# A 64-expert router product regrouped: sixteen float32 products of 64 columns become eight rounded-float32 products of 512 columns

## The edit

The two parts of the router are laid side by side as one stationary side of 128 columns, and y, in its two rounded parts, streams past it 512 tokens wide. That gives the products of both router parts with both parts of y, as a transposed result of 128 rows (64 for the high part of the router, 64 for the low). ScalarE copies it out of PSUM, four transposes turn it, and VectorE adds the two halves in one reduction. The split of y is made in chunk 5 instead of at the end, so that the router product can take it; the buffers of the x columns and of the y columns become two pairs that alternate from block to block, and a turn of the loop holds two blocks. The pieces of the expert selection are dealt out to other chunks.

```diff
-        rt = sb("router_t", [P, KC, E])
+        rt = sb("router_hl", [P, KC, 2 * E], F32R)
...
-            xt = [sb("xt_h", [P, KC, TB], F32R), sb("xt_l", [P, KC, TB], F32R)]
+            cols = [[sb(f"cols{n}_h", [P, KC, TB], F32R), sb(f"cols{n}_l", [P, KC, TB], F32R)] for n in range(2)]
             yt = sb("yt", [P, KC, TB])
-            yp = [sb("y_h", [P, KC, TB], F32R), sb("y_l", [P, KC, TB], F32R)]
+            lt = sb("lt", [P, TB])
...
-                def route(q):
+                def route(q, v):
+
+                    pe.wait_ge(dve_yl, KC * (q + 1))
                     pe.wait_ge(act_yrow, TT * q + 3)
+                    for k in range(KC):
+                        for b in range(2):
+                            last = nc.tensor.matmul(misc[1][:], rt[:, k, :], cols[v][b][:, k, :],
+                                                    start=(k == b == 0), stop=(k == KC - 1 and b == 1))
+                    last.then_inc(pe_lt, 1)
+
+                def turn_logits(q):
+                    pe.wait_ge(act_yrow, TT * q + TT)
+                    pe.wait_ge(act_lt, q + 1)
                     for t in range(TT):
-                        for k in range(KC):
-                            last = nc.tensor.matmul(misc[1][:, t * E:(t + 1) * E], yt[:, k, t * P:(t + 1) * P], rt[:, k, :],
-                                                    start=(k == 0), stop=(k == KC - 1))
+                        last = nc.tensor.transpose(misc[0][:, t * P:(t + 1) * P], lt[:, t * P:(t + 1) * P], ident[:])
                     last.then_inc(pe_lg, 1)
...
-                        if c == (3 if prep else 2):
+                        if c == 3:
                             ranks(i, prep)
+                        if prep and c == NCH - 1:
+                            route(i + 1, 1 - v)
                         if c:
                             down(i, c - 1)
...
-                        if prep and c == 7:
-                            route(i + 1)
+                        if prep and c == NCH - 1:
+                            turn_logits(i + 1)
...
-                with pe.Fori(1, NBLK - 1) as i:
-                    body(i, True)
-                body(NBLK - 1, False)
+                with pe.Fori(0, NBLK // 2 - 1) as g:
+                    body(2 * g + 1, True, 1)
+                    body(2 * g + 2, True, 0)
+                body(NBLK - 1, False, 1)
...
+                def logits_out(q):
+                    act.wait_ge(pe_lt, q + 1)
+                    if some(q):
+                        act.wait_ge(pe_lg, q)
+                    nc.scalar.copy(lt[:], misc[1][:]).then_inc(act_lt, 1)
...
+                        if prep and c == 5:
+                            y_high(i + 1, 1 - v)
...
                     if prep:
-                        y_high(i + 1)
+                        logits_out(i + 1)
                         scores(i + 1)
...
+                def logits(q):
+                    dve.wait_ge(pe_lg, q + 1)
+                    if some(q):
+                        dve.wait_ge(act_sc, q)
+                    nc.vector.tensor_reduce(lg[:], misc[0][:].rearrange("p (t b e) -> p t e b", t=TT, b=2), AX_X,
+                                            ALU.add).then_inc(dve_lg, 1)
...
-                pieces_of = {0: 2, 1: 1, 3: 1, 4: 1, 5: 2, 6: 2}
-                pieces_of_last = {0: 3, 2: 2, 3: 2, 4: 2}
+                pieces_of = {0: 1, 1: 1, 2: 1, 3: 1, 4: 2, 5: 1, 6: 2}
+                pieces_of_last = {0: 2, 1: 1, 3: 3, 4: 3}
```

More of the change, by code:

```diff
@@ L255, in _ @@
                 dve.wait_ge(turned, 2)
-                nc.vector.tensor_copy(rt[:].rearrange("p k e -> p (k e)"), bank[3][:, 0:KC * E]).then_inc(copied, 1)
+                rt_full = bank[3][:, 0:KC * E].rearrange("p (k e) -> p k e", e=E)
+                nc.vector.tensor_copy(rt[:, :, 0:E], rt_full).then_inc(copied, 1)
+                dve.wait_ge(copied, 2)
+                sub_exact(nc, rt[:, :, E:2 * E], rt_full, rt[:, :, 0:E])
                 dve.wait_ge(st_mm, 1)
@@ L302, in build @@
             mask = sb("mask", [P, TT, E], BF16)
-            wn = sb("wn", [P, TT, E])
+            wn, lg = sbi, t1
             sl = sb("sl", [P, TT, E])
@@ L324, in build @@
             act_yh, dve_yl = sem("act_yh"), sem("dve_yl")
-            pe_lg, act_sc, dve_sc = sem("pe_lg"), sem("act_sc"), sem("dve_sc")
+            pe_lt, act_lt, pe_lg, dve_lg = sem("pe_lt"), sem("act_lt"), sem("pe_lg"), sem("dve_lg")
+            act_sc, dve_sc = sem("act_sc"), sem("dve_sc")
             pe_g, act_sg, pe_u, dve_h = sem("pe_g"), sem("act_sg"), sem("pe_u"), sem("dve_h")
@@ L424, in turn_x @@
                         if not first:
-                            if some(TT * q):
-                                pe.wait_ge(act_yrow, TT * q)
+                            pe.wait_ge(dve_lg, q)
                     elif k == 1:
                         if not first:
-                            if some(q):
-                                pe.wait_ge(act_sc, q)
+                            pe.wait_ge(act_lt, q)
                     else:
@@ L435, in turn_x, with make_y @@
                     last.then_inc(pe_tx, 1)
-                def make_y(q, m, first):
+                def make_y(q, m, first, v):
+                    xt = cols[v]
                     if m == 0:
@@ L470, in ranks @@
                     else:
-                        pe.wait_ge(act_yrow, TT * NBLK)
+                        pe.wait_ge(dve_lg, NBLK)
                     pe.wait_ge(dve_mask, i + 1)
@@ L477, in ranks, with gate @@
                     last.then_inc(pe_rank, 1)
-                def gate(i, c):
+                def gate(i, c, yp):
                     if c == 0:
@@ L485, in gate, with up @@
                              range(KC)).then_inc(pe_g, 1)
-                def up(i, c):
+                def up(i, c, yp):
                     if some(NCH * i + c):
@@ L503, in down, with body @@
                     last.then_inc(pe_d, 1)
-                def body(i, prep):
+                def body(i, prep, v):
                     for c in range(NCH):
-                        gate(i, c)
-                        up(i, c)
-                        if c == (3 if prep else 2):
+                        gate(i, c, cols[v])
+                        up(i, c, cols[v])
+                        if c == 3:
                             ranks(i, prep)
+                        if prep and c == NCH - 1:
+                            route(i + 1, 1 - v)
                         if c:
@@ L516, in body @@
                         if prep and c in (3, 4):
-                            make_y(i + 1, 2 * (c - 3), False)
-                            make_y(i + 1, 2 * (c - 3) + 1, False)
+                            make_y(i + 1, 2 * (c - 3), False, 1 - v)
+                            make_y(i + 1, 2 * (c - 3) + 1, False, 1 - v)
                         if prep and c in (5, 6):
@@ L528, in _, with x_high @@
                 for m in range(KC):
-                    make_y(0, m, True)
+                    make_y(0, m, True, 0)
                 for t in range(TT):
                     turn_y(0, t)
-                route(0)
-                body(0, True)
-                with pe.Fori(1, NBLK - 1) as i:
-                    body(i, True)
-                body(NBLK - 1, False)
+                route(0, 0)
+                turn_logits(0)
+                body(0, True, 0)
+                with pe.Fori(0, NBLK // 2 - 1) as g:
+                    body(2 * g + 1, True, 1)
+                    body(2 * g + 2, True, 0)
+                body(NBLK - 1, False, 1)
             @blk.scalar
             def _(act):
-                def x_high(q, k):
+                def x_high(q, k, v):
                     act.wait_ge(pe_tx, KC * q + k + 1)
@@ L543, in x_high @@
                         act.wait_ge(dve_cur, q + 1)
-                        if some(KC * q):
-                            act.wait_ge(pe_y, KC * q)
-                    nc.scalar.activation(xt[0][:, k, :], misc[k % 2][:], ACT.Copy, scale=cur[:, k:k + 1]).then_inc(act_xth, 1)
+                        if some(NCH * (q - 1)):
+                            act.wait_ge(pe_u, NCH * (q - 1))
+                    nc.scalar.activation(cols[v][0][:, k, :], misc[k % 2][:], ACT.Copy, scale=cur[:, k:k + 1]).then_inc(act_xth, 1)
                 def y_scale(q, m):
@@ L550, in y_scale @@
                     if m == 0:
-                        if some(q):
-                            act.wait_ge(pe_lg, q)
                         if some(KC * q):
@@ L562, in y_row, with y_high @@
                     nc.scalar.copy(yrow[:, t % 2, :], misc[(t + 1) % 2][:]).then_inc(act_yrow, 1)
-                def y_high(q):
+                def y_high(q, v):
                     act.wait_ge(dve_y, KC * (q + 1))
-                    if some(NCH * q):
-                        act.wait_ge(pe_u, NCH * q)
+                    act.wait_ge(pe_y, KC * (q + 1))
                     for k in range(KC):
```

(53 more changed lines are left out.)

## The program it belongs to

```python
# conditioned linear layer: 8 x 1024 tokens of 512 channels
styles = w @ (affine_w * gain).T + affine_b
y = jnp.einsum('blc,oc->blo', x * styles[:, None, :], weight) * dcoefs[:, None, :]
y = jnp.clip(y + bias, -256.0, 256.0)
# shared expert, width 1024
shared = jax.nn.silu(xf @ sh_gate_w) * (xf @ sh_up_w) @ sh_down_w
# router: 64 experts in 8 groups, the best 4 groups, the best 8 experts
scores = jax.nn.sigmoid(xf @ router_w.T)
sb = scores + e_bias
...
# routed experts, width 256, weighted and added
g = jax.lax.ragged_dot(sorted_x, gate_w, group_sizes)
u = jax.lax.ragged_dot(sorted_x, up_w, group_sizes)
o = jax.lax.ragged_dot(jax.nn.silu(g) * u, down_w, group_sizes)
x = x + shared + routed        # xf is y with batch and length merged
```

## The kernel as it stood

| what | value |
|---|---|
| time, median of 3 runs (lowest to highest) | 4456.83 us (4451.37 to 4459.96) |
| span of the profiled execution (its own time is not listed apart) | 4399.4 us |
| TensorE busy over the span | 4019.9 us, 91% |
| VectorE, ScalarE, GpSimd busy | 37%, 32%, 45% |
| mean granted clock of TensorE | 0.947 |
| TensorE busy from 100 to 1500 us (inside the dense stage) | 1209.75 us of 1400, clock 0.90 |
| TensorE busy from 1900 to 4400 us (second stage) | 2416.64 us of 2500, clock 0.99 |

### Its profile

How to read it: one execution, slowest core, us unless ns; L and a number is a source line. 1 busy time by engine, 2 the same in 40 slices (tenths; PEclk the granted TensorE clock), 3 DMA queues, 4 the chain that set the end, 5 groups by cost and what they waited for, 6 DMA issues and landing times.

```text
span 4399.4 us, 90773 instructions
## 1 busy us (share of the span) xinstructions
PE 4019.9 (91%) x19474; PEld 3273.9 (74%) x19475; DVE 1640.3 (37%) x3485; ACT 1424.1 (32%) x2790; POOL 1959.6 (45%) x1598
## 2 busy tenths in 40 slices
PE   7888988888888886999999999999889999999997
PEld 6766776676676674788878888787668888888886
DVE  4444444444444444333333333333433333333332
ACT  3222222222222221334343344343543343444333
POOL 1232333233343323555555555555455555555554
PEclk8888988898898898999999999999999999999998
DMA  4111111111111111566666666666866666666665
GB/s 161 39 39 38 38 43 38 38 43 39 43 43 38 38 38 35 109 111 124 111 134 113 111 123 128 126 119 125 207 146 116 124 120 115 122 126 122 113 110 105
DMA packets 372915, 408.33 MB, mean 93 GB/s; under 512 B 192457, under 2 KB 227409, under 8 KB 372881
## 3 DMA queue, kind: packets, MB, share of 16 engines
q0 software_dynamic: 135872, 280.60, 35.4%
q1 hardware_dynamic: 237010, 127.35, 11.5%
HBM read 228.83 MB, written 178.93 MB: 93 GB/s over the span
## 4 chain that ended last, share of the span: by engine, by line
PE 27%; DMA 16%; SPq 9%; issue 7%; POOLq 0%; DVE 0%; DVEq 0%; ACT 0%; POOL 0%; ACTq 0%
PE bank L1056 16%; DMA out_dram<-o_rows,list_s 9%; PE bank L1074 8%; SPq L903 6%; DMA list_g<-slot_list 4%; SPq L938 2%; DMA raw_d<-in_L_ffn_down_w_dram 2%; PE bank L1047 2%; PE bank L1065 1%; SPq L955 1%; DMA raw_gu<-in_L_ffn_up_w_dram 0%; POOLq L903 0%; DVE w_dn_l L30 0%; DMA list_s<-slot_list 0%; SPq L957 0%
## 5 line engine op out<-in xcount | busy, mean ns | idle before, releaser
L1009 POOL DMA_INDIRECT out_dram<-o_rows,list_s x532 | 866.6, 1629 | 743.6 <-DMA list_g<-slot_list 370.9
L396 POOL DMA_INDIRECT slot_list<-ent,pos x512 | 522.1, 1020 | 1150.5 <-DVE ent L738 983.3
L1056 PE MATMUL bank<-w_gu_h,x_h 128*128 x2128 | 885.4, 416 | 43.2 <-DVE w_dn_l L30 43.2
L1056 PE MATMUL bank<-w_gu_h,x_l 128*128 x2128 | 844.2, 397 | 0.0
L1056 PE MATMUL bank<-w_gu_l,x_h 128*128 x2128 | 832.6, 391 | 0.0
L993 POOL DMA_INDIRECT x_rows<-y_rows,list_g x536 | 551.8, 1030 | 510.3 <-issue 311.6
L1213 DVE TENSOR_TENSOR e_hf<-bank,e_sg 128x256 f32<-128x256 f32 x532 | 225.6, 424 | 1081.4 <-ACT e_sg L1123 638.0
L30 DVE TENSOR_TENSOR x_l<-bank,x_h 128x512 fp32r<-128x512 f32 x533 | 368.0, 690 | 651.3 <-ACT x_h L1117 407.2
L1117 ACT CAST x_h<-bank 128x512 fp32r<-128x512 f32 x533 | 313.1, 587 | 631.6 <-PE bank L1047 572.0
L1056 PEld LDWEIGHTS bank<-w_gu_h,x_h 128*128 128x128 f32 x2128 | 400.8, 188 | 113.0 <-issue 46.9
L1123 ACT ACTIVATE e_sg<-bank 128x256 f32<-128x256 f32 x532 | 203.9, 383 | 838.2 <-PE bank L1056 794.8
(11 more groups left out here) (196 smaller groups left out, 5985.0 us busy)
## 6 DMA issues: line engine op xcount, KB each, us to landing
xin<-in_x_dram SPq DMA_DIRECT2D x16, 1024.0 KB
y_rows<-yrow SPq DMA_DIRECT2D x64, 256.0 KB
stage_d<-in_x_dram SPq DMA_DIRECT2D x16, 1024.0 KB
out_dram<-stage_d SPq DMA_DIRECT2D x16, 1024.0 KB
raw_gu<-in_L_ffn_gate_w_dram SPq DMA_DIRECT2D x29, 512.0 KB
raw_gu<-in_L_ffn_up_w_dram SPq DMA_DIRECT2D x29, 512.0 KB
raw_d<-in_L_ffn_down_w_dram SPq DMA_DIRECT2D x29, 512.0 KB
list_g<-slot_list SPq DMA_DIRECT2D x536, 1.0 KB
```

The lines of the kernel that those rows point to most:

```text
L396: nc.gpsimd.indirect_dma_start(slots, bass.IndirectOffsetOnAxis(ap=pos[:, t, k:k + 1], axis=0), ent[:, t, k, :], None).then_inc(scattered, 16)
L1009: nc.gpsimd.indirect_dma_start(out, bass.IndirectOffsetOnAxis(ap=ls[u][:, 0:1].bitcast(U32), axis=0), og[u][:], None, compute_op=ALU.add). ...
L1056: last = nc.tensor.matmul(b_gu[u % 2][:], xp[a][:, u % 2, k, :], wgu[b][:, bass.ds(place, 1), k, :].rearrange("p a n -> p (a n)"), start=( ...
```

## On the chip

The kernel now needs 2.8% less time.

| | before | after |
|---|---|---|
| time, median (lowest to highest) | 4456.1 us (4451.37 to 4459.96, 4 runs) | 4334.7 us (4311.05 to 4348.61, 4 runs) |
| ratio after to before, 95% interval | | 0.9721 (0.9689 to 0.9753) |
| span of the profiled execution | 4399.4 us | 4309.3 us |
| mean granted clock of TensorE | 0.947 | 0.963 |
| first matmul of the second stage starts at | 1761.6 us | 1668.9 us |

The kernel is 2.8% faster, 121 us, where 33 were forecast. The two traces differ by 90.1 us, and all of it arises in the dense stage: the second stage begins 92.7 us earlier. (The profiled execution of before was 57 us shorter than its timed median, that of after 25 us; so the pair of traces shows 90 of the 121 us, and what the other runs of before lost beyond that no trace here shows.)

The account below looks back on a forecast made before the run. TensorE was taken to set the pace in the dense stage, with the second stage untouched. Direct router saving of 14 us plus 20 us from the stall gave 34 us off 4456.8, about 4423 us, range 4385 to 4465.

Parts of the forecast that it names:

- The length of the stall itself, about 20 us, should stay.: Dense stage, once a block while GpSimd scatters: the stretch in which instructions reach TensorE one by one keeps its length.
- the work that each instruction brings: In the stall, wider router instructions and somewhat earlier scatters save 2 us a block in half to all blocks, 15 to 30 us.
- The direct saving: Undisturbed router on TensorE: 2.63 us in place of 3.48 us a block, saving 0.85 us, 14 us in 16 blocks.
- The products: New router on TensorE: eight products of 512 columns at a pitch of 0.23 us take 1.84 us a block.
- the turned logits: New router on TensorE: four transposes, as eight records, take 0.79 us a block.
- The added hand-overs: Copy of the logits and their reduction run beside down products of about 2.8 us each, staying off TensorE's path.
- the denser dealing: Before the clips of y: with the logits' turn, could cost 2 us a block beyond the saving, near 4490 us; slower 0.12.

## Review

### Why the prediction was wrong

The kernel took 4334.7 us against 4456.1, 2.8% less; 4423 us had been forecast, with 4385 as the lowest. The direction was right, the size was not.

- **The main cause of the measured outcome is not the router but the new dealing of the pieces of the expert selection, which cuts GpSimd's burst of scatters and so shortens a stall of TensorE, ScalarE and VectorE.** With that dealing alone, in the kernel before, the time was 4351.2 us against 4452.0, 101 us less; with the old dealing put back into the changed kernel it was 4454.0 us, no gain at all. Between the traces of the two kernels, the loss to scatters shrinks by 75 us, and the router brings 17 us. Before, in most blocks, the 32 scatters ran as one burst of 42 us, and TensorE was starved for its last 20 us. After, they run as 24 and 8 with 10 us between. The fourth list of slots was always made behind work of chunk 6; with the new dealing the burst starts 7 us earlier against the chunks, so the stall begins before that work and delays it, and the burst breaks off for lack of a list.
- **The step that failed: "The length of the stall itself, about 20 us, should stay."** It was taken as fixed, and no reason was given. The stall shrank to about 15 us (731 to 746) where it was 22 (785 to 806), because the burst is cut. A pause between the 16th and the 17th scatter, alone, in the kernel before, took the time from 4452.0 to 4302.7 us: what counts is the length of an unbroken burst.
- **The estimate of 15 to 30 us from "the work that each instruction brings" was wrong in its reason.** The stall did leave the router, but for the transposes of y, which are narrow too: 90.0 us of gaps stand ahead of them. And where the stall did meet wide products, the down products behind the new router with the old dealing put back, nothing was saved: the new copy of the logits on ScalarE was held up, behind ScalarE's and VectorE's own starved work, and TensorE waited 107.3 us for it over 11 waits, up to 17.3 us.
- **The direct saving was forecast too small, and mattered little.** 14 us were forecast, 0.85 us a block; without scatters the two kernels differ by 16.8 us as a whole, and by 1.30 us a block between the first and the last add of results. The products came as summed (1.82 us for eight, 1.84 forecast). The term too large was that of the turned logits: 0.35 us, four records, not 0.79 us for eight. Those 0.79 us were read from a line of eight records, the transposes of two chunks of x, where a single turn has four.
- **The added hand-overs cost nothing in most blocks of the changed kernel, as forecast:** the copy of the logits was done 2 us before TensorE turned it. This holds only while the stall lies elsewhere. In the two blocks whose scatters ran 30 and 28 unbroken, TensorE stood still for 10.0 and 16.1 us ahead of the turned logits. The forecast named the denser dealing as the strongest way to a slower time; it was the source of the gain.

The rows for the right answer were in the trace of before: 15.25 us of GpSimd work in the starved window of 20, gaps that end 3 us after the last scatter, and two blocks in which a pause of six to seven microseconds cut the burst and which took 89.8 and 91.9 us, where blocks with a whole burst took 105.8 to 112.7. The forecast asked neither what starts nor what stops a burst, although the diff moved the pieces that feed it.

### What to carry to other kernels

When a profile shows short gaps of no visible cause on several engines at once, look for the engine that is issuing in that stretch, and for what breaks its burst: a single wait in the middle of 32 indirect scatters was worth 149 us here, more than the whole change. Compare the blocks of one trace with each other, too: those that are shorter may already hold the experiment. A diff that reorders side work for an engine off the critical path can be worth more than the one that gives it its name, so cost every line that moves. A new hand-over between engines is free only where neither is starved; place it away from the stretch in which they are.

### What the runs showed of the hardware

- GpSimd's indirect scatters starve engines that wait for none of them. With a scatter every 1.27 us, TensorE ran on for 18 to 22 us and then got an instruction or a few about every 1.4 us or 2.1 us; ScalarE stood still for 19.1 us and VectorE for 18.9 us in the block of the changed kernel shown above. In the block shown of the kernel with the pause, the first gap of over 1 us came about 16 us into the second burst of 16. Without scatters there was no such gap.
- Indirect transfers that do not come in long bursts did not do this: in the second stage of the kernel before, GpSimd issues 1068 of them (of other sizes than the scatters), waits for other engines and transfers in between, and from 1900 to 4300 us the gaps of TensorE marked "issue" sum to 2.2 us.
- The granted clock falls with it, as busy time does: 0.64 of full speed in a starved window before, and wide products with records of 0.63 us in place of 0.39 us for two to three microseconds afterwards, at a granted clock of 0.50 from 807 to 809 us (the lower of the two levels, 1.2 GHz), before 2.4 GHz returns.
- What is short in the stall is open. The arrival of instructions is one reading. Another is that the engines cannot hand on their records: the Trainium skill, page "NOTIFIC — the notification-queue block", section 7.1, "Overflow: three behaviours, one of which stalls the engine", says that the block's inner queues hold back whoever writes to them when they fill. No run here tells the two apart, since each run of this case has its spans and clocks from such records.
